# A two-layer transformer stack with two sorted mixtures of experts: register reads a quad ahead, and rows turned by transposing transfers

## The chip, the cores and the metric

One core of a Trainium2 chip runs the whole program in one launch. The metric is the device time of that launch in microseconds; the median of three runs is given.

## What is computed

The input `x` is 4 batches x 1024 tokens x 128 features, float32. Four sublayers follow each other, each adding to `x` what it makes of the normalised `x`: a gated scan along the sequence, a feed-forward with 8 experts of which each token uses one, an attention, and a feed-forward with 16 experts of which each token uses four. Cut to what matters here:

```
x = x + scan(_layernorm(x))
x = x + ffn0(_layernorm(x))    # E=8, F=512: h = relu(xn @ W1[e] + b1[e]);  y = (h @ W2[e] + b2[e]) * gate
x = x + attn(_layernorm(x))
x = x + ffn1(_layernorm(x))    # E=16, top 4, I=256: sum over 4 experts of
                               # (gelu(x @ w1[e] + b1[e]) @ w2[e] + b2[e]) * weight
```

## The kernel before

**Sorting.** Each feed-forward sorts its token rows by expert in HBM: GpSimd scatters rows with indirect transfers into a scratch tensor in which every tile of 128 rows belongs to one expert. Four tiles are a **quad** (512 rows). The expert number of each tile stands as an integer in SBUF (`tex` for the first feed-forward, `tex1` for the second). TensorE's sequencer reads it into a register (`values_load_multi_w_load_instructions`, lines 1446 and 1529) and works out the address of that expert's weights from it, with a few register operations ahead of the matmuls that use it. All products are made of float16 halves: `product` (lines 1378 to 1380) is hi x hi, hi x lo and lo x hi, and a bias row is added by one more matmul.

**First feed-forward.** 12 quads, from the functions `quad` on TensorE, ScalarE and VectorE. Float32 rows come in through `xs_t` (SyncE, line 455), are turned by four TensorE transposes (`turned`, line 1387), scaled by ScalarE (`features`, lines 691 and 694) and split by VectorE (line 1094); VectorE also makes the selector of the bias (line 1096). `hidden` makes a tile's 512 hidden values (4 x 4 matmuls), ScalarE and VectorE split them (lines 702 and 1117), and `output` (lines 1473 to 1476), two tiles later (`LAG = 2`), makes its result. Quads 2 to 9 run in a hardware loop of four rounds with two quads each, on TensorE, ScalarE and VectorE; there the waits and the place of the expert numbers are themselves worked out in registers. At its start a quad reads six numbers: those of its own four tiles and of the last two of the quad before, whose output is still to be made. So the reads begin at places 2, 6, 10 and so on of `tex`. Quad 0 reads four, from place 0, and a last read takes two.

**Second feed-forward.** 48 quads, written out in full. Sorted rows are float16, 128 values of the high part and 128 of the low part. SyncE's queue alternates, in this order: `rows_in(q)` (line 486, 256 KB into one of four rooms in `xs_t` and `wA`), then `rows_out(q - 3)` (line 493), which waits until VectorE has copied the result of quad q - 3 (line 1336). On TensorE a quad is:

```
experts = experts_of1(q * TB, TB)          # read four numbers
for pr in range(2):
    hidden1(q, pr, ...)                    # two tiles: 16 matmuls
    if pr == 0: turned1(q + 1, 1 - par)    # eight transposes, line 1524
    output1(q - 1, pr, ...)                # two tiles: 14 matmuls
```

ScalarE copies the turned rows out of PSUM into `xg1` (`features1`, line 732), a quad ahead of their use, and applies the Gelu twice per half quad (lines 739 and 741). VectorE makes the low half (line 1330), copies results (line 1336) and, from quad 22 on, adds gathered results to `x` (`combine`, line 1343). GpSimd scatters the rows of each batch (line 596) and gathers its results (line 607); a batch is 12 quads, and gathering may begin when its last quad is stored.

Of the kernel before, what the change touches and what calls it, by code (L numbers as in the profile page):

```python
# [22 lines left out]
P = 128  # L23
# [5 lines left out]
def build(nc, L0_attn_x, L0_attn_W, L0_ffn_Wr, L0_ffn_br, L0_ffn_ln_g, L0_ffn_ln_b, L0_ffn_W1, L0_ffn_b1,  # L29
# [4 lines left out]
    TB = 4  # L34
# [33 lines left out]
    with ExitStack() as ctx:  # L68
# [164 lines left out]
        def xn_tile(t):  # L233

            if t < GT:
# [13 lines left out]
        xs1_t = [room[:].rearrange("p q t n -> p (q t n)").bitcast(F16).rearrange("p (q t a n) -> p q t a n", q=2, t=TB, a=2)[:, k]  # L249
                 for room in (xs_t, wA_rows) for k in range(2)]  # L250
        xg1 = wB[:].rearrange("p a n -> p (a n)").bitcast(F16).rearrange("p (q a n) -> p q a n", q=2, a=2)
# [94 lines left out]
        xs1_tr = sem("xs1_tr")  # L346
        xg1_done = sem("xg1_done")
# [67 lines left out]
        def _(sp):  # L415
# [60 lines left out]
            def rows_in(q):  # L476

                b, k = q // QB, q % QB
                if k == 0:
                    sp.wait_ge(scattered1[b], 16 * JT * K1)  # L480
                if q == 2:
# [4 lines left out]
                sp.dma_start(xs1_t[q % XS1].rearrange("p t a n -> p t (a n)"),  # L486
                             xs1_dram[b][k * N:(k + 1) * N, :].rearrange("(t p) d -> p t d", p=P)).then_inc(in_xs1[q % XS1], 16)
# [129 lines left out]
        def _(act):  # L617
# [101 lines left out]
            quad(0, 0)  # L719
            quad(1, 1)  # L720
            with act.Fori(1, PAIRS - 1) as p:
                for par in range(2):
                    quad(p * 2 + par, par)
                    scaled_weights(p * 2 + par - 2)
            quad(QUADS - 2, 0)
            quad(QUADS - 1, 1, next_features=False)

            def features1(q, par):

                act.wait_ge(xs1_tr, q + 1)  # L730
                after(act, h1_mm, (q - 1) * 2)
                nc.scalar.copy(xg1[:, par].rearrange("p a n -> p (a n)"), ps[:, 0, :].bitcast(F16)).then_inc(xg1_done, 1)  # L732

            def quad1(q, par):
                for pr in range(2):
# [6 lines left out]
                    if pr == 0 and q + 1 < Q1:  # L742
                        features1(q + 1, 1 - par)

# [134 lines left out]
            features1(0, 0)  # L879
# [15 lines left out]
        def _(dve):  # L895
# [228 lines left out]
            quad(1, 1)  # L1124
            with dve.Fori(1, PAIRS - 1) as p:
                for par in range(2):
                    quad(p * 2 + par, par)
            quad(QUADS - 2, 0)
            quad(QUADS - 1, 1, next_features=False)
# [243 lines left out]
        def _(pe):  # L1373
# [105 lines left out]
            def quad(q, par, next_quad=True):  # L1479

                if isinstance(q, int) and q == 0:
                    experts = (None,) * LAG + experts_of(0, TB)
                else:
                    experts = experts_of(q * TB - LAG, LAG + TB)
                for t in range(TB):
                    if t == 1 and next_quad:
                        turned(q + 1, 1 - par)
                    hidden(q, t, par, experts[LAG + t])
                    if t >= LAG:
                        output(q, t - LAG, par, experts[t])  # L1490
                    elif not (isinstance(q, int) and q == 0):
                        output(q - 1, t + TB - LAG, 1 - par, experts[t])
# [5 lines left out]
            quad(0, 0)  # L1498
            quad(1, 1)
            with pe.Fori(1, PAIRS - 1) as p:  # L1500
                for par in range(2):
                    quad(p * 2 + par, par)
            quad(QUADS - 2, 0)
            quad(QUADS - 1, 1, next_quad=False)
            for t, expert in enumerate(experts_of(QUADS * TB - LAG, LAG)):
                output(QUADS - 1, TB - LAG + t, 1, expert)
# [9 lines left out]

# [251 lines left out]
```

## Time and profile before

| | |
|---|---|
| three runs | 802.5, 803.82, 805.35 us; median 803.82 us |
| the profiled execution | 805.28 us, of which the span of its instructions is 803.5 us |
| mean granted TensorE clock | 0.853 of full speed |
| busy share of the span | TensorE matmul 68%, VectorE 63%, ScalarE 51%, GpSimd 45% |
| first feed-forward (from its first matmul to its last output) | 132 to 246 us |
| gather, sum and attention | 247 to 490 us |
| second feed-forward | 495 to 754 us |
| last gather, sum and store | 754 to 803.5 us |

Engines in the rows: PE is TensorE's matmul side, PEld its weight loads, PEldq what its sequencer does itself (register reads and register arithmetic), DVE is VectorE, ACT ScalarE, POOL GpSimd, SP or SPq SyncE and its queue. A timeline row gives the start in us, the duration in us, the engine, the line, the operation, and in brackets the idle time before it with what ended it. TensorE's matmuls overlap; a 128x128 one is shown with some 0.22 us though the next may start 0.06 us later, so it is the starts that tell the pace. A row of waits gives the total in us, how often, and the longest. A row of one line's instructions gives the shortest, median and longest duration in ns, and the first and last start. A row of a stretch gives its length, the busy time of PE, PEld, DVE, ACT and POOL, the granted clock, the busy share of the DMA engines and GB/s. "issue" is time in which nothing that the profile shows was waited for.

### The profile page before, as it was taken

Reading aid. Unit: us, or ns where it says so; the run is one execution under the profiler, and the core shown is the slowest. Engines: PE = TensorE matmul, PEld = TensorE weight load, DVE = VectorE, ACT = ScalarE, POOL = GpSimd, SP = SyncE. Lnnn points to the kernel's source line nnn. Section 1 sums busy time; section 2 is a strip of 40 time slices with the busy share of each in tenths; the row PEclk is TensorE's granted clock in tenths of the full one; section 3 lists DMA queues with packets and bytes.
Section 4 is the critical chain, followed back from the end, with each engine's and each line's share of the span. In section 5 each row is a group of like instructions: output and inputs, shape, how many; then the busy total and the mean of one; then the engine's idle time right before and its main releaser. Section 6 shows DMA issues by size and latency. Waiting matters only on the chain.

```text
span 803.5 us, 18255 instructions
## 1 busy us (share of the span) xinstructions
PE 545.1 (68%) x6237; PEld 430.1 (54%) x6249; DVE 507.9 (63%) x1288; ACT 412.3 (51%) x714; POOL 361.2 (45%) x371
## 2 busy tenths in 40 slices
PE   2452914787882428897969685788999998988400
PEld 1221814677772213555637385677777777777300
DVE  4598992545557896869898928466334654666322
ACT  3672812444446436467656843866565656655100
POOL 3000067100704822222067677764777774275275
PEclk9775555999997558999989986999999999999855
DMA  8991017311311051000011121344555556455221
GB/s 246 409 419 50 0 42 256 110 53 54 105 40 53 26 163 47 1 2 1 1 40 51 62 77 51 113 140 129 145 156 154 154 154 168 118 159 155 86 65 52
DMA packets 96027, 86.52 MB, mean 108 GB/s; under 512 B 8944, under 2 KB 83392, under 8 KB 95952
## 3 DMA queue, kind: packets, MB, share of 16 engines
q1 hardware_dynamic: 85712, 64.48, 25.4%
q0 software_dynamic: 10240, 20.99, 8.9%
q8 instruction: 52, 0.85, 0.4%
q14 instruction: 23, 0.19, 0.1%
HBM read 39.31 MB, written 46.14 MB: 106 GB/s over the span
## 4 chain that ended last, share of the span: by engine, by line
PE 42%; DVE 21%; DMA 10%; issue 10%; POOL 9%; ACT 8%; SPq 0%; POOLq 0%; ACTq 0%; DVEq 0%
PE ps L1378 6%; DMA xs_t<-xs_scratch 5%; PE ps L1380 4%; PE ps L1379 4%; DMA wA<-xs_scratch 4%; POOL stage_b L607 4%; DVE h_parts L1287 3%; PE ps L1387 3%; PE ps L1524 2%; PE ps L1473 2%; PE ps L1565 2%; DVE x L1144 2%; POOL xs_scratch L561 2%; PE ps L1657 2%; PE ps L1549 2%
## 5 line engine op out<-in xcount | busy, mean ns | idle before, releaser
L1378 PE MATMUL ps<-wB,w_hi 128*128 128x128 f16 x576 | 131.8, 229 | 43.4 <-issue 13.7
L1330 DVE TENSOR_TENSOR h_parts<-h,h_parts 128x512 f16<-128x512 f32 x96 | 66.2, 691 | 111.4 <-ACT h_parts L741 92.5
L1379 PE MATMUL ps<-wB,w_hi 128*128 128x128 f16 x576 | 129.0, 224 | 0.0
L1380 PE MATMUL ps<-wB,w_lo 128*128 128x128 f16 x576 | 128.7, 223 | 0.0
L739 ACT ACTIVATE h<-ps 128x512 f32<-128x512 f32 x96 | 57.4, 598 | 93.9 <-PE ps L1549 93.3
L1378 PEld LDWEIGHTS ps<-wB,w_hi 128*128 x576 | 56.9, 99 | 63.1 <-issue 54.6
L1549 PE MATMUL ps<-sel,c_rows 128*128 128x128 f16 x384 | 85.1, 222 | 0.0
L1565 PE MATMUL ps<-w_parts,h_parts 128*128 x384 | 84.4, 226 | 0.1
L1566 PE MATMUL ps<-w_parts,h_parts 128*128 x384 | 82.2, 220 | 0.0
L1564 PE MATMUL ps<-w_parts,h_parts 128*128 x384 | 81.8, 224 | 0.0
L607 POOL DMA_INDIRECT stage_b<-ys_scratch,pos x64 | 61.4, 960 | 40.0 <-issue 38.4
L607 POOL DMA_INDIRECT stage_a<-ys_scratch,pos x64 | 60.7, 948 | 41.4 <-issue 41.4
L568 POOL DMA_INDIRECT h_parts<-ys_scratch,pos x32 | 30.6, 956 | 95.2 <-DMA ys_scratch<-ysb 86.0
L1117 DVE SCALAR_TENSOR_TENSOR s_lo<-ps,s_hi 128x512 f16<-128x512 f32 x48 | 33.1, 689 | 51.6 <-ACT s_hi L702 50.7
L561 POOL DMA_INDIRECT xs_scratch<-h,pos x16 | 17.0, 1065 | 98.5 <-DVE pos L1057 93.9
L702 ACT ACTIVATE s_hi<-ps 128x512 f16<-128x512 f32 x48 | 28.6, 595 | 63.0 <-PE ps L1460 63.0
L1379 PEld LDWEIGHTS ps<-wB,w_hi 128*128 x576 | 58.2, 101 | 0.2
L1380 PEld LDWEIGHTS ps<-wB,w_lo 128*128 x576 | 56.9, 99 | 1.6
L741 ACT ACTIVATE h_parts<-ps 128x512 f16<-128x512 f32 x96 | 56.9, 593 | 0.0
L596 POOL DMA_INDIRECT xs_scratch<-s_hi,pos x32 | 34.2, 1068 | 43.4 <-DVE pos L1259 34.0
L1657 PE MATMUL ps<-v_hi,stage_b 128*128 128x130 f16 x256 | 47.6, 227 | 7.5 <-DVE h_parts L1287 7.5
L732 ACT COPY wB<-ps 128x1024 f16<-128x1024 f16 x48 | 48.9, 1018 | 3.2 <-PE ps L1524 3.0
(287 smaller groups left out, 1883.3 us busy)
## 6 DMA issues: line engine op xcount, KB each, us to landing
xs_scratch<-ysb SPq DMA_DIRECT2D x30, 512.0 KB, 8.2
ys_scratch<-ysb SPq DMA_DIRECT2D x60, 256.0 KB, 2.4
xs_t<-xs_scratch SPq DMA_DIRECT2D x36, 256.0 KB, 3.1
wA<-xs_scratch SPq DMA_DIRECT2D x24, 256.0 KB
x<-in_L_attn_x_dram SPq DMA_DIRECT2D x4, 512.0 KB, 6.2
stage_a<-in_L_ffn_W_dram SPq DMA_DIRECT2D x1, 2048.0 KB, 8.4
stage_b<-in_L_ffn_W_dram SPq DMA_DIRECT2D x1, 2048.0 KB, 14.8
stage_a<-in_L_ffn_w_dram SPq DMA_DIRECT2D x1, 2048.0 KB, 10.4
```

Source lines behind the costliest of these rows:

```text
L607: nc.gpsimd.indirect_dma_start(yg1[b % 2][:, t, k, :], None, ys1_dram[b], bass.IndirectOffsetOnAxis(pos1[:, b, t * K1 + k:t * K1 + k + 1], ...
L739: nc.scalar.activation(h32[:, buf, :], ps[:, 2 + buf, :], ACT.Gelu, scale=1.0 / WS)
L741: nc.scalar.activation(h_hi[:, buf, :], ps[:, 2 + buf, :], ACT.Gelu, scale=1.0 / WS).then_inc(gelu1, 1)
L1330: TT(h_lo[:, buf, :], h32[:, buf, :], h_hi[:, buf, :], ALU.subtract).then_inc(lo1, 1)
L1378: mm(out, a[0], b[0], start=True, stop=False)
L1379: mm(out, a[0], b[1], start=False, stop=False)
L1380: return mm(out, a[1], b[0], start=False, stop=last)
L1549: ins = mm(o, c1_rows[:, c * P:(c + 1) * P], one_expert(q * TB + t), start=False, stop=True)
L1564: mm(o, h_hi[:, buf, cols], both[:, 0:P], start=c == 0, stop=False)
L1565: mm(o, h_hi[:, buf, cols], both[:, P:2 * P], start=False, stop=False)
L1566: mm(o, h_lo[:, buf, cols], both[:, 0:P], start=False, stop=False)
L1657: mm(o, ph, v_hi[:, kt, :], start=kt == 0, stop=False)
```

## The change

Two things. **Expert numbers.** The loops over quads 2 to 9 of the first feed-forward are written out on TensorE, ScalarE and VectorE. Each feed-forward reads the four numbers of quad q + 1 during quad q: in the first behind the four transposes of `turned` (before `hidden` of tile 1), in the second between `hidden1` of the first half and `output1`; the numbers of the quad before are kept in registers. **Rows.** In the second feed-forward two transposing transfers (`dma_start_transpose`, one for the high and one for the low part, 512 rows x 128 values each) bring a quad's rows turned into one of four rooms in `wB` and `wA`, from which `hidden1` reads them directly. The eight transposes, the copy of ScalarE (line 732) and their semaphores are gone. `rows_in` for quad q now waits until `hidden1` of quad q - 4 is done, and that of quad 0 waits for the attention's last use of `wA` and `wB`.

```diff
                 if q >= XS1:
-                    sp.wait_ge(xs1_tr, q - XS1 + 1)
-                sp.dma_start(xs1_t[q % XS1]..., xs1_dram[b][k * N:(k + 1) * N, :]...).then_inc(in_xs1[q % XS1], 16)
+                    sp.wait_ge(h1_mm, 2 * (q - XS1 + 1))
+                for a in range(2):
+                    sp.dma_start_transpose(xg1[q % XS1][:, a, :], xs1_dram[b][k * N:(k + 1) * N, a * D:(a + 1) * D]).then_inc(in_xs1[q % XS1], 16)
...
-            def features1(q, par):
-                act.wait_ge(xs1_tr, q + 1)
-                after(act, h1_mm, (q - 1) * 2)
-                nc.scalar.copy(xg1[:, par]..., ps[:, 0, :].bitcast(F16)).then_inc(xg1_done, 1)
...
-            def quad(q, par, next_quad=True):
-                if isinstance(q, int) and q == 0:
-                    experts = (None,) * LAG + experts_of(0, TB)
-                else:
-                    experts = experts_of(q * TB - LAG, LAG + TB)
+            def quad(q, par, before, experts):
+                coming = None
                 for t in range(TB):
-                    if t == 1 and next_quad:
+                    if t == 1 and q + 1 < QUADS:
                         turned(q + 1, 1 - par)
-                    hidden(q, t, par, experts[LAG + t])
+                        coming = experts_of((q + 1) * TB, TB)
+                    hidden(q, t, par, experts[t])
...
-            with pe.Fori(1, PAIRS - 1) as p:
-                for par in range(2):
-                    quad(p * 2 + par, par)
...
+            before, experts = None, experts_of(0, TB)
+            for q in range(QUADS):
+                before, experts = quad(q, q % 2, before, experts)
...
-            def quad1(q, par, before):
-                experts = experts_of1(q * TB, TB)
+            def quad1(q, par, before, experts):
+                coming = None
                 for pr in range(2):
                     hidden1(q, pr, par, experts[2 * pr:2 * pr + 2])
                     if pr == 0 and q + 1 < Q1:
-                        turned1(q + 1, 1 - par)
+                        if q + 1 == 2 * QB:
+                            pe.wait_ge(r_tex, 2 * B)
+                        coming = experts_of1((q + 1) * TB, TB)
```

## Rows read from the trace of the kernel before

**Rows 1.** The chain that ended last, in order of time, four pieces.

```profile
129.89 14.40 DMA xs_t<-xs_scratch
...
646.95 5.41 DMA wA<-xs_scratch
...
753.92 2.81 issue
...
795.66 2.44 DMA stage_b<-ys_scratch,pos
```

**Rows 2.** Waits of PE from 128 to 250 us, the first feed-forward.

```profile
PE ps L1378 <- issue: 10.1, 6, 2.1
PE ps L1378 <- DVE s_lo L1117: 7.3, 5, 1.6
...
PE ps L1473 <- issue: 0.6, 2, 0.4
```

**Rows 3.** Register reads: all of L1446, two single ones, and all of L1529.

```profile
L1446 PEldq TENSOR_LOAD <-tex x13: 520/1500/2057, 128.2 to 243.6; - x13
...
L1446 PEldq TENSOR_LOAD <-tex x1: 1937/1937/1937, 178.7 to 178.7; - x1
...
L1446 PEldq TENSOR_LOAD <-tex x1: 689/689/689, 243.6 to 243.6; - x1
...
L1529 PEldq TENSOR_LOAD <-tex x48: 327/331/861, 494.6 to 745.2; - x48
```

**Rows 4.** Quads 3, 4, 8 and 10 of the first feed-forward as stretches.

```profile
160.80:170.60 9.80, 7.62 (x104) 6.66 (x104) 5.18 (x10) 4.61 (x8) 0.00 (x0) 1.00 0.21 58
170.60:181.10 10.50, 9.01 (x104) 8.04 (x104) 5.08 (x10) 4.61 (x8) 0.00 (x0) 0.84 0.18 50
...
209.20:219.40 10.20, 8.69 (x104) 8.06 (x104) 5.18 (x10) 4.61 (x8) 7.76 (x9) 0.83 0.32 82
...
228.40:237.00 8.60, 7.29 (x104) 6.67 (x104) 4.97 (x10) 3.58 (x6) 0.00 (x0) 1.00 0.10 30
```

**Rows 5.** Timeline of PE in quad 4: end of tile 1's hidden, last output.

```profile
175.62 0.22 PE L1460 MATMUL ps<-wC,b_rows 128*128 128x128 f16 x1
...
179.55 0.22 PE L1474 MATMUL ps<-w_parts,s_lo 128*128 x1
```

**Rows 6.** Timeline of DVE, the selector made for quad 5.

```profile
178.58 0.48 DVE L1096 TENSOR_SCALAR wC<-texf,erow 128x512 f16 x1
```

**Rows 7.** Timeline of PE, quad 27 of the second feed-forward.

```profile
640.51 0.23 PE L1378 MATMUL ps<-wB,w_hi 128*128 128x128 f16 x1 [0.30 <-issue]
...
641.56 0.61 PE L1524 MATMUL ps<-ident,xs_t 128*128 128x128 f16 x8
...
642.00 0.22 PE L1564 MATMUL ps<-w_parts,h_parts 128*128 x1
...
642.93 0.23 PE L1378 MATMUL ps<-wB,w_hi 128*128 128x128 f16 x1
...
643.96 0.23 PE L1564 MATMUL ps<-w_parts,h_parts 128*128 x1
...
644.96 0.22 PE L1567 MATMUL ps<-c_rows,sel 128*128 128x128 f16 x1
...
645.51 0.23 PE L1378 MATMUL ps<-wB,w_hi 128*128 128x128 f16 x1 [0.33 <-ACT h_parts L741]
```

**Rows 8.** Timeline of SP: the loads for quads 28 and 29.

```profile
636.73 0.52 SPq L486 DMA_DIRECT2D xs_t<-xs_scratch  x1
...
641.88 0.51 SPq L486 DMA_DIRECT2D xs_t<-xs_scratch  x1
```

**Rows 9.** Who waited for the loads of line 486, 515 to 750 us.

```profile
PE ps L1524: 6.8, 9
```

**Rows 10.** The second feed-forward as a stretch, 620 to 650 us.

```profile
620.00:650.00 30.00, 28.06 (x407) 24.08 (x408) 19.44 (x42) 18.22 (x30) 21.71 (x24) 1.00 0.59 158
```

**Rows 11.** Timeline of POOL: first gathers of batches 1 and 2.

```profile
634.85 0.94 POOL L607 DMA_INDIRECT stage_b<-ys_scratch,pos  x1 [1.59 <-DMA ys_scratch<-ysb]
...
697.53 0.94 POOL L607 DMA_INDIRECT stage_a<-ys_scratch,pos  x1 [22.22 <-issue]
```

More of the change, by code:

```diff
@@ L718, in _ @@
             features(0, 0)
-            quad(0, 0)
-            quad(1, 1)
-            with act.Fori(1, PAIRS - 1) as p:
-                for par in range(2):
-                    quad(p * 2 + par, par)
-                    scaled_weights(p * 2 + par - 2)
-            quad(QUADS - 2, 0)
-            quad(QUADS - 1, 1, next_features=False)
-            def features1(q, par):
-                act.wait_ge(xs1_tr, q + 1)
-                after(act, h1_mm, (q - 1) * 2)
-                nc.scalar.copy(xg1[:, par].rearrange("p a n -> p (a n)"), ps[:, 0, :].bitcast(F16)).then_inc(xg1_done, 1)
+            for q in range(QUADS):
+                quad(q, q % 2, next_features=q + 1 < QUADS)
+                if 2 <= q < QUADS - 2:
+                    scaled_weights(q - 2)
             def quad1(q, par):
@@ L1123, in _ @@
             dve.wait_ge(zinit1, 16 * B * (SB // JT))
[L1124 to L1129, printed above, removed]
+            for q in range(1, QUADS):
+                quad(q, q % 2, next_features=q + 1 < QUADS)
             for pair in range(2):
@@ L1497, in _ @@
             turned(0, 0)
-            quad(0, 0)
-            quad(1, 1)
-            with pe.Fori(1, PAIRS - 1) as p:
[L1501 to L1506, printed above, removed]
+            before, experts = None, experts_of(0, TB)
+            for q in range(QUADS):
+                before, experts = quad(q, q % 2, before, experts)
+            for t in range(TB - LAG, TB):
+                output(QUADS - 1, t, 1, before[t])
             def turned_block(i, k):
@@ L1515, in turned_block @@
                 turn([xh[:, i % 2, t, :] for t in range(TB)], turn_bank(i, k), transposed)
-            def turned1(q, par):
-                pe.wait_ge(in_xs1[q % XS1], 16 * (q // XS1 + 1))
-                after(pe, xg1_done, q)
-                both = ps[:, 0, :].bitcast(F16)
-                for a in range(2):
-                    for t in range(TB):
-                        ins = nc.tensor.transpose(both[:, a * N + t * P:a * N + (t + 1) * P], xs1_t[q % XS1][:, t, a, :], ident16[:])
-                ins.then_inc(xs1_tr, 1)
             def experts_of1(tile, n):
@@ L1539, in hidden1 @@
                 if pr == 0:
-                    pe.wait_ge(xg1_done, q + 1)
+                    pe.wait_ge(in_xs1[q % XS1], 32 * (q // XS1 + 1))
                 after(pe, gelu1, q * 2 + pr - 3)
@@ L1725, in _ @@
             pe.wait_ge(r_cntread, B - 1)
[L1726 removed]
+            before, experts = None, experts_of1(0, TB)
             for q in range(Q1):
[L1728 to L1730 removed]
+                before, experts = quad1(q, q % 2, before, experts)
                 if q in (3, 4):
@@ L1740, in _ @@
             for pr in range(2):
-                output1(Q1 - 1, pr, 1, experts[2 * pr:2 * pr + 2])
+                output1(Q1 - 1, pr, 1, before[2 * pr:2 * pr + 2])
 _INS = ["L0_attn_x", "L0_attn_W", "L0_ffn_Wr", "L0_ffn_br", "L0_ffn_ln_g", "L0_ffn_ln_b", "L0_ffn_W1", "L0_ffn_b1",
```

30 lines of the change are left out of this document (9 added, 21 removed).

## The prediction

> **What bounds the kernel now.** The first view to read is the chain that ended last, in order of time [rows 1]. It tells four stages apart. Up to 144.3 us the first feed-forward waits for transfers: the load of quad 2 stands behind two weight loads of 2 MB each and takes 14.4 us, so what is saved ahead of it is given back there. From there to 246 us TensorE sets the pace. The attention hangs on the first feed-forward by its gather, and nothing of it is edited: it moves as a block. In the second feed-forward the chain goes to and fro between TensorE and the loads of line 486, and behind its last store stands a tail of fixed length: 2.8 us, 32 gathers, and the last landing at 798.1 us. So a microsecond taken from either feed-forward after 144.3 us is one off the end.
>
> The second view is the waits of TensorE in the first feed-forward [rows 2]. 17.4 us of idle time stand before line 1378, 11 times. No operand explains them: in quad 4 the selector for quad 5, the last thing that its first matmul needs, is ready at 178.58 + 0.48 = 179.06 us [rows 6], while TensorE issues its last output at 179.55 us [rows 5] and goes on only some 1.6 us later. The third view, what the sequencer does itself, names the cause [rows 3]: a read of six numbers takes 1.46 to 2.06 us (11 of the 13 reads of line 1446), and the sequencer does nothing else meanwhile. It works ahead of the array, though: the read of quad 5 began at 178.7 us, 0.85 us before that last output was issued. So a read costs only what it lasts beyond the array's backlog.
>
> The fourth view is one quad of the second feed-forward [rows 7]. From 640.51 to 645.51 us is 5.00 us, with 60 product matmuls and 8 transposes. Here the sequencer sets the pace: the second half's 14 output matmuls take 1.06 us (643.96 to the 644.96 us start of the last, plus 0.06), 0.076 each. Behind the transposes, which need no address worked out and let the sequencer get ahead, the same 14 take 0.93 us (642.00 to 642.93).
>
> **First feed-forward, part by part.** *Reads.* The duration isn't in proportion to the count: four numbers cost 0.52 us in quad 0 and 0.33 us as the median of 48 reads in the second feed-forward, two cost 0.69, six at least 1.46 [rows 3]. The four start at a multiple of four numbers, the two and the six don't. All reads after the change are of the cheap kind, so I take 0.33 to 0.52 us for each of twelve. Each stands behind four float32 transposes, at a place where the array has a backlog: the 0.85 us seen above is more than 0.52. So I cost it at nothing; without that cover it would be 0.5 x 10 = 5 us. The idle time that goes is 17.4 less 0.5 (quad 1, ahead of 144.3 us) plus 0.4 before the last outputs [rows 2]: 17.3 us. The Trainium skill ("Runtime: NRT & Kernel Launch", section Instruction fetch mechanics) puts a register load at about 200 ns per register. By it six would take 1.2 us and four 0.8, which the rows contradict both ways; at 0.8 us a read would still be just inside the backlog, and the sum would stay.
>
> *Loops.* Written out, the waits and places are constants. Quad 10, already so, keeps TensorE busy for 7.29 us; the six loop quads at full clock 7.38 to 7.62, the slowest being quad 3 [rows 4], 1.3 us more in all than six of quad 10. VectorE and ScalarE, at 5.2 and 4.6 us a quad, aren't near the bound, so nothing is gained from their loops. *Clock.* Quads 4 and 8 ran with a mean granted clock of 0.84 and 0.83, thus partly at 1.2 GHz, each behind an idle stretch, and were busy 9.01 and 8.69 us [rows 4]. If that goes with the idle time, 1.7 + 1.4 = 3.1 us come back. Bounds for the clock are 0 and 3.1. *What may be late next.* The selector was ready 3.2 us after the end of tile 1's hidden products (175.62 + 0.22 to 179.06); TensorE's own work between takes 3.7 us (to 179.55) [rows 5, 6]. The margin is some 0.5 us: the chain ScalarE, VectorE, TensorE comes close, but doesn't take the place of the read.
>
> Sum: 17.3 + 1.3 + 3.1 = 21.7 us if all works. I take 20, a little off for the thin margin. The low end is 13: a read of four that takes 1.46 us as the six did would leave 0.6 us beyond the backlog, ten times, and half the clock term.
>
> **Second feed-forward.** *Transposes.* They take 0.44 us (641.56 to 642.00), but the outputs behind them lose their head start of 1.06 - 0.93 = 0.13. With the small step between hidden and transposes this gives 0.37 us a quad (0.44 + 0.06 - 0.13): 47 x 0.37 = 17.4 us. Bounds: 0.29 if the sequencer needs more for the rest, 0.50 if nothing is lost: 13.6 to 23.5. *Reads.* 0.33 us moves from the quad's start to behind `hidden1`. There the sequencer has no backlog (it is slower than the array), so the stall moves and stays: I cost the move at nothing. Were it hidden, 47 x 0.33 = 15.5 us more would come; nothing in the trace gives it a cover. *ScalarE's copy* is some 1.0 us a quad on an engine that is busy 18.2 of 30 us [rows 10]: off the path. *Loads.* TensorE stood idle 6.8 us, 9 times, for loads that came late [rows 9]. The reason is the lead: the load of quad 28 is issued at 636.73 and turned at 641.56, 4.83 us later [rows 7, 8], and landings behind an issue run to 5.41 us [rows 1]. After the change a quad's rows are needed at its start instead of inside the quad before it: 645.51 - 636.73 = 8.8 us now, 8.0 at the new pace. So I add the 6.8 us. Sum: 17.4 + 6.8 = 24 us, the steady quad going from 5.0 to 4.6 us. *Rooms.* The new wait on `h1_mm` is met long before: queued ahead of it is a store whose data come after that `hidden1`. Quad 0's load now waits for the attention, which still leaves tens of microseconds. *GpSimd* gathers batch 1 from 634.85 and batch 2 from 697.53 us, after 22 idle us [rows 11]; a pace some 8% faster uses up part of that gap and none of the end's.
>
> **The transfer itself** has no row. Its bounds come from the plain load of the same bytes: below, nothing changes (4.8 to 5.4 us to landing, well inside 8.0); above, the two don't overlap, 2 x 4.8 = 9.6 us a quad. The DMA engines are busy 0.59 of the stretch [rows 10], so doubling what the loads take of them (less than half of that) still fits. I take a landing below 8 us.
>
> Total: 20 + 24 = 44. The sum is made against the profiled execution, 805.3 us, which is 1.5 us above the median; 803.8 - 44 = 760 us.
>
> **The rivals.**
>
> *A. The forecast.* Both parts work: 760, by itself 748 to 772. Chance 0.58.
>
> *B. One part gives little.* Either TensorE still stalls at the first feed-forward's reads (13 us or less there), or pairs of transfers land now and then beyond 8 us and give back some 10 us. 772 to 798, typically 780. For it: the margin of 0.5 us and the busy DMA engines. Chance 0.22.
>
> *C. The transposing transfers become the bound.* Place: `hidden1`'s wait on `in_xs1`. If the two of a quad move one after the other at the plain load's latency, a quad takes 9.6 us, the stage 48 x 9.6 = 461 instead of 257 us (495 to 752), and the kernel 803.8 + 204 - 20 = 988 us. It decides from the point where a pair takes (257 + 20) / 48 = 5.8 us of the queue: beyond that the kernel is slower than before. Against it: the plain loads and stores share the queue without such gaps. For it: nothing in the trace shows this kind of transfer. Chance 0.15. The Trainium skill ("VectorE: DVE Perf Modes", section The three transpose paths) has 1309 ns for 128x128 by the DMA crossbar and 390 ns by TensorE; eight blocks one after the other would be 10.5 us a quad, and the kernel at about 1030 us. Its page "Advanced Engine Details and Errata", section X-Bar Transpose (TRN2), has such transfers as fast as regular ones, which gives A. The trace's transposes start 0.055 us apart, so the first page's figure is no price of a stream on TensorE at least; what its other figure is worth no row shows.
>
> *D. No change that can be told from none*, between 0.3% to either side (801.4 to 806.2 us, about what a measurement of this kernel can tell): a pair at 5.7 us, by chance. 0.02. *E. Faster than A's range*, with the reads hidden in both stages: 745 or below. 0.03.
>
> **How the numbers follow.** Faster is A, B and E, 0.83; within 0.3%, D, 0.02; slower, C, 0.15. The range is A's with B's, 748 to 798, holding 0.80.
>
> **What would show it.** Reads of line 1446's successor: twelve, each 0.33 to 0.52 us, and no idle time over 0.3 us before the first hidden product of quads 2 to 11; a clock of 1.0 throughout; the stage from 144 us shorter by 20. In the second feed-forward: a quad of 4.6 us, its read behind the first 16 matmuls followed by an idle stretch of some 0.4 us, and no wait for line 486. Wrong would be idle time ended by the transfers into `wB` and `wA`, a quad above 5.0 us, or reads of 1.5 us.

## The result: 768.9 us, 35 us faster

The changed kernel takes 768.89 us (median of 4 runs, 766.5 to 772.07) against 803.74 us for the kernel before on the same chip (4 runs, 802.5 to 805.35): a ratio of 0.9568, 95% interval 0.9528 to 0.9607. The forecast was 760 us with a range of 748 to 798. The gain is 35 us where 44 were forecast. The two profiled executions differ by more, 805.3 to 766.5 us: that of before was among the slowest of its runs, that of after was the fastest. The stages below are read from these two, so they sum to 38.9 us of span (803.5 to 764.6) and not to 35.

The profile of the kernel after begins with its page, parts 1 and 2.

```profile
span 764.6 us, 17175 instructions
## 1 busy us (share of the span) xinstructions
PE 530.9 (69%) x5864; PEld 409.1 (54%) x5864; DVE 508.4 (66%) x1288; ACT 367.9 (48%) x666; POOL 364.3 (48%) x371
...
DMA  8992004723321060000011151475778979587221
```

TensorE's busy share is as before, the span is shorter, and the row of the DMA engines has risen to 7, 8 and 9 tenths in the last third, where the transposing transfers run.

**The chain that ended last.** It gives the marks between the stages: the last store of each feed-forward, and the tail.

```profile
228.75 2.27 DMA ys_scratch<-ysb
...
712.51 2.40 DMA ys_scratch<-ysb
714.91 2.82 issue
...
756.77 2.43 DMA stage_b<-ys_scratch,pos
```

In the chain of the kernel before the same two stores stand like this.

```profile
247.18 2.56 DMA ys_scratch<-ysb
...
751.66 2.27 DMA ys_scratch<-ysb
```

The first feed-forward ends 18.4 us earlier (20 forecast). The next mark is the first product of the second feed-forward, at 495.1 us before and 475.8 us after: the gather, the sum and the attention moved as a block and took 0.9 us less. From there to the last copy of a result it was 257.9 us (to 753.0) and is 238.1 us (to 713.8): 19.8 us, where 24 were forecast. The tail is the same to 0.3 us: the 2.82 us behind the last store answer to 2.81 [rows 1], and the last landing to 2.44.

**The register reads.** All reads of the first and of the second feed-forward, shortest, median and longest in ns, first and last start in us.

```profile
L1425 PEldq TENSOR_LOAD <-tex x12: 330/333/518, 128.6 to 213.7; - x12
...
L1493 PEldq TENSOR_LOAD <-tex x48: 328/332/365, 475.3 to 702.7; - x48
```

They answer to [rows 3]. Thirteen reads with a median of 1.50 us have become twelve with one of 0.33 us.

**TensorE's waits in the first feed-forward**, 128 to 232 us: the whole answer.

```profile
PE ps L1366 <- DMA xs_t<-xs_scratch: 23.3, 4, 19.0
PE ps L1357 <- DVE wC L1079: 3.0, 1, 3.0
PE ps L1577 <- DVE ysb L1091: 1.1, 1, 1.1
```

Nothing is left of the idle time of [rows 2]. What remains are loads: 19.0 us ahead of quad 0, as before (18.98), and three of them within the stage.

```profile
144.88 0.66 PE L1366 MATMUL ps<-ident,xs_t 128*128 128x128 f32 x4 [3.12 <-DMA xs_t<-xs_scratch]
...
198.25 0.66 PE L1366 MATMUL ps<-ident,xs_t 128*128 128x128 f32 x4 [0.75 <-DMA xs_t<-xs_scratch]
...
213.70 0.65 PE L1366 MATMUL ps<-ident,xs_t 128*128 128x128 f32 x4 [0.39 <-DMA xs_t<-xs_scratch]
```

The first stood there before too, with 1.39 us (at 144.33 us); it takes what was saved ahead of it. The other two are new.

**Stretches of the first feed-forward**, from one quad's four transposes to the next's: length, busy time of PE, granted clock, share of the DMA engines, GB/s. Of the kernel after, quads 2 to 4 of the stage's transposes:

```profile
144.88:153.56 8.68, 8.68 (x105) 0.80 0.26 71
153.56:160.70 7.14, 7.04 (x106) 1.00 0.27 76
160.70:168.08 7.38, 7.38 (x105) 1.00 0.27 73
```

From 153.56 to 213.70 us every stretch has a clock of 1.00. The one behind the wait of 3.12 us has 0.80 and is busy for 8.68 us, where its counterpart of before, behind 1.39 us of idle time, had 1.00 and 7.38 us.

**The second feed-forward**, 620 to 650 us, with columns as in [rows 10]:

```profile
620.00:650.00 30.00, 27.48 (x366) 22.09 (x365) 17.78 (x37) 13.58 (x26) 22.83 (x24) 1.00 0.86 180
```

ScalarE fell from 18.22 to 13.58 us, and the DMA engines rose from 0.59 to 0.86. The bytes rose much less, from 158 to 180 GB/s; what differs is the kind of packet. In this stretch the kernel after sends 7434 packets under 512 bytes, the kernel before 571. What the transfers cost SyncE stands in the rows of their line:

```profile
L484 SPq DMA_TRANSPOSE wB<-xs_scratch x48: 1141/1262/2611, 444.2 to 690.9; - x48
L484 SPq DMA_TRANSPOSE wA<-xs_scratch x48: 1197/1262/2701, 450.2 to 700.1; - x48
```

An issue of 1.26 us, twice a quad, against 0.52 us once [rows 8]. A quad leaves room for it.

**One quad of it.** The first and the last of four copies of results by VectorE (line 1315), one a quad:

```profile
600.22 0.68 DVE L1315 COPY ysb<-ps 128x512 f32<-128x512 f32 x1
...
614.83 0.68 DVE L1315 COPY ysb<-ps 128x512 f32<-128x512 f32 x1
```

The quad takes 4.87 us, (614.83 - 600.22) / 3, not 4.6. Taken over the 35 steps between the copies of quads 10 and 45, the median quad was 5.06 us and is 4.88. TensorE in the quad from 609.26 us:

```profile
609.26 0.23 PE L1357 MATMUL ps<-wA,w_hi 128*128 128x128 f16 x1
...
610.22 0.22 PE L1513 MATMUL ps<-sel,c_rows 128*128 128x128 f16 x1
610.83 0.23 PE L1528 MATMUL ps<-w_parts,h_parts 128*128 x1 [0.39 <-DVE ysb L1315]
...
611.93 0.23 PE L1357 MATMUL ps<-wA,w_hi 128*128 128x128 f16 x1
...
612.96 0.23 PE L1528 MATMUL ps<-w_parts,h_parts 128*128 x1
...
614.12 0.23 PE L1357 MATMUL ps<-wB,w_hi 128*128 128x128 f16 x1
```

The stall behind the first sixteen matmuls is 0.61 - 0.06 = 0.55 us. The read lies in it, and so does VectorE's copy of the quad before, which ends at 610.68 us. The waits of the whole stage (474 to 716 us) name the copy, and no transfer:

```profile
PE ps L1528 <- DVE ysb L1315: 12.5, 35, 0.5
PE ps L1357 <- DVE rank L1233: 4.6, 1, 4.6
PE ps L1528 <- DVE h_parts L1309: 2.3, 3, 1.3
PE ps L1528 <- issue: 1.8, 5, 0.4
```

### The profile page after: what moved, and what is told of

Its sections match the earlier page's. It is cut to its first block, busy times and chain, and to the rows that moved or that the text cites. A ratio compares the mean times of both kernels' runs of the same rounds, so it can differ in the third digit from the quotient of the medians.

```text
span 764.6 us, 17175 instructions
## 1 busy us (share of the span) xinstructions
PE 530.9 (69%) x5864; PEld 409.1 (54%) x5864; DVE 508.4 (66%) x1288; ACT 367.9 (48%) x666; POOL 364.3 (48%) x371
## 4 chain that ended last, share of the span: by engine, by line
PE 38%; DVE 26%; issue 12%; POOL 10%; ACT 9%; DMA 5%; POOLq 0%; SPq 0%; ACTq 0%; DVEq 0%
PE ps L1357 4%; POOL stage_b L604 4%; DVE h_parts L1266 4%; PE ps L1359 4%; DMA xs_t<-xs_scratch 4%; PE ps L1358 3%; PE ps L1529 3%; DVE ysb L1315 3%; PE ps L1366 3%; ACT h_parts L728 3%; PE ps L1528 3%; PE ps L1452 2%; PE ps L1623 2%; DVE x L1123 2%; POOL xs_scratch L558 2%
## 5 line engine op out<-in xcount | busy, mean ns | idle before, releaser
L1528 PE MATMUL ps<-w_parts,h_parts 128*128 x384 | 85.1, 225 | 16.8 <-DVE ysb L1315 12.5
L1357 PE MATMUL ps<-wB,w_hi 128*128 128x128 f16 x384 | 87.5, 228 | 7.7 <-DVE rank L1233 4.6
L1529 PE MATMUL ps<-w_parts,h_parts 128*128 x384 | 87.2, 227 | 0.3
L1358 PE MATMUL ps<-wB,w_hi 128*128 128x128 f16 x384 | 86.0, 224 | 0.0
L1359 PE MATMUL ps<-wB,w_lo 128*128 128x128 f16 x384 | 86.0, 224 | 0.0
L1530 PE MATMUL ps<-w_parts,h_parts 128*128 x384 | 84.0, 219 | 0.0
L604 POOL DMA_INDIRECT stage_a<-ys_scratch,pos x64 | 63.0, 985 | 31.6 <-issue 31.6
L558 POOL DMA_INDIRECT xs_scratch<-h,pos x16 | 17.0, 1064 | 98.9 <-DVE pos L1040 94.3
L1528 PEld LDWEIGHTS ps<-w_parts,h_parts 128*128 128x128 f16 x384 | 36.9, 96 | 29.7 <-issue 25.2
L1624 PE MATMUL ps<-v_lo,stage_b 128*128 128x130 f16 x256 | 48.7, 228 | 0.0
L1625 PE MATMUL ps<-v_hi,h_parts 128*128 128x130 f16 x256 | 48.6, 228 | 0.0
L1322 DVE SCALAR_TENSOR_TENSOR x<-stage_b,gate,x 128x128 f32<-128x128 f32 x64 | 22.2, 353 | 37.5 <-DMA stage_b<-ys_scratch,pos 35.8
## 6 DMA issues: line engine op xcount, KB each, us to landing
xs_scratch<-ysb SPq DMA_DIRECT2D x30, 512.0 KB, 10.5
stage_a<-in_L_ffn_w_dram SPq DMA_DIRECT2D x1, 2048.0 KB, 10.5
```

Source lines behind the costliest of these rows:

```text
L604: nc.gpsimd.indirect_dma_start(yg1[b % 2][:, t, k, :], None, ys1_dram[b], bass.IndirectOffsetOnAxis(pos1[:, b, t * K1 + k:t * K1 + k + 1], ...
L1357: mm(out, a[0], b[0], start=True, stop=False)
L1358: mm(out, a[0], b[1], start=False, stop=False)
L1359: return mm(out, a[1], b[0], start=False, stop=last)
L1528: mm(o, h_hi[:, buf, cols], both[:, 0:P], start=c == 0, stop=False)
L1529: mm(o, h_hi[:, buf, cols], both[:, P:2 * P], start=False, stop=False)
```

## The experiments

Ten kernels, in four groups. Where a ratio is given, it is to the kernel before on the same chip (medians of before there: 806.56, 805.38 and 804.1 us). Two numbers place a gain: the start of the last store of the first feed-forward, and the stretch between the first and the last of the 48 copies of results, which leaves out both ends of the second feed-forward.

| kernel | median us | ratio, 95% interval | last store, first | first to last copy, second |
|---|---|---|---|---|
| before | 803.74 | 1 | 247.18 | 245.8 |
| after | 768.89 | 0.9568 (0.9528 to 0.9607) | 228.75 | 227.7 |
| first part alone | 786.04 | 0.9767 (0.9725 to 0.9809) | 230.52 | 241.5 |
| second part alone | 788.41 | 0.9778 (0.975 to 0.9807) | 250.33 | 228.5 |
| loops written out | 798.76 | 0.9895 (0.9846 to 0.9945) | 244.71 | 242.0 |
| eight numbers, first | 798.07 | 0.9899 (0.987 to 0.9929) | 241.99 | 243.1 |
| read at the start | 770.91 | 0.9565 (0.9525 to 0.9604) | 230.91 | 230.0 |
| copy first | 769.65 | 0.955 (0.9522 to 0.9579) | 230.83 | 228.6 |
| both placings | 769.26 | 0.9555 (0.9524 to 0.9585) | 233.93 | 228.6 |
| eight numbers, second | 767.17 | 0.9533 (0.9503 to 0.9563) | 229.22 | 226.0 |
| fixed experts | 758.76 (one run) | | | 218.0 |
| one room | 956.26 (one run) | | 231.36 | 411.9 |

The fourth column must be read with care. The last store also moves with the load of quad 2, which no edit touches: that quad's transposes start at 144.33 us in the trace of the kernel before and at 144.88 to 147.72 us in all others. From there to the last store it is 102.9 us before and 103.8 with the second part alone, 97.7 with the loops written out, 94.3 with eight numbers, and 83.6 to 87.2 in the seven kernels with the changed first feed-forward (83.9 in the kernel after).

### The two parts, one at a time

The first kernel takes over the first feed-forward of the change alone, the second the second alone.

```diff
 first part alone (against before)
-                    experts = experts_of(q * TB - LAG, LAG + TB)
+                        coming = experts_of((q + 1) * TB, TB)
-            with pe.Fori(1, PAIRS - 1) as p:
+            for q in range(QUADS):
...
 second part alone (against before)
-                sp.dma_start(xs1_t[q % XS1]...
+                for a in range(2):
+                    sp.dma_start_transpose(xg1[q % XS1][:, a, :], ...
-                experts = experts_of1(q * TB, TB)
+                        coming = experts_of1((q + 1) * TB, TB)
```

> The first feed-forward's part alone: loops written out and numbers read a quad ahead; the second feed-forward as before. Theory of the sum: the two parts add, because the attention between them moves as a block. In the trace of the changed kernel the last store of the first feed-forward goes out 18.4 us earlier (228.75 against 247.18 us), so this kernel takes 803.7 - 18.4 = 785 us, and its second feed-forward lasts 257 us as before. Rival: the part gets its gain only together with the other; then it is within 5 us of 803.7 or the second feed-forward's length changes by more than 2 us.

> The second feed-forward's part alone: transposing transfers and the read a quad ahead; the first feed-forward looped and with six-number reads as before. Theory of the sum: the rest of what was measured, some 17 to 20 us, so 784 to 787 us; a steady quad of 4.87 us as in the changed kernel. Rival: the transfers disturb the rest (the attention, the gathers), and the gain is 5 us or less, or they profit from the other part, and it is over 25 us.

Measured: 0.9767 and 0.9778, that is 20.5 and 18.2 us, each against the kernel before on the same chip. The product of the ratios is 0.955, the whole change 0.9568: the parts add, and neither hides the other. In the first kernel's trace the reads are 328/332/652 ns and the last store of the first feed-forward starts at 230.52 us, 16.7 us earlier. Its second feed-forward, which was not edited, has 4.3 us less between first and last copy (241.5 against 245.8). That is more than the 2 us which the rival named as its sign, but the rival's other sign, a gain only with both parts together, is absent. The rows of waits say where most of it comes from.

```profile
PE ps L1511 <- DMA xs_t<-xs_scratch: 1.7, 3, 0.7
...
PE ps L1511 <- DMA wA<-xs_scratch: 0.6, 1, 0.6
```

2.3 us of late loads instead of 6.8 [rows 9]. With an unedited stage this changed from one kernel to the next (2.3, 2.7 and 3.8 us in this kernel and the two of the next section); why is not shown. In the second kernel the reads of the first feed-forward are again 517/1589/1947 ns, and the idle time before its hidden products is back:

```profile
PE ps L1365 <- issue: 9.5, 5, 2.1
PE ps L1365 <- DVE s_lo L1104: 6.8, 5, 1.5
```

### What makes a read dear: loops, count or place

One kernel writes out the three loops and keeps the reads of six numbers at the quad's start. The other keeps the loops and reads eight numbers from a multiple of four, of which six are used.

```diff
 loops written out (the same on ScalarE and VectorE)
-            with pe.Fori(1, PAIRS - 1) as p:
-                for par in range(2):
-                    quad(p * 2 + par, par)
+            for q in range(QUADS):
+                quad(q, q % 2, next_quad=q + 1 < QUADS)
...
 eight numbers in the first feed-forward
-                    experts = experts_of(q * TB - LAG, LAG + TB)
+                    experts = experts_of(q * TB - TB, 2 * TB)[TB - LAG:]
```

> The kernel before with its three loops written out and nothing else: a quad of the first feed-forward still reads six numbers at its start. Theory of the read: the idle time before a quad's first hidden product stays (some 1.3 to 1.7 us, ten times) and the kernel is only 1 to 4 us faster, 800 to 803 us (1.3 us of slower loop quads, perhaps some of the clock). Rival: the loop's register arithmetic and its branch are the cause; then the idle time goes and the kernel is 12 us or more faster.

> The kernel before, where each quad but the first reads eight numbers from a multiple of four (of which it uses the last six) instead of six from a place two behind one. Theory of the place: a read that starts at a multiple of four is moved in one piece per four numbers and takes 0.33 to 0.7 us instead of 1.46 to 2.06; ten reads save about 1 us each, and the kernel takes 790 to 795 us. Rival, the theory of the count: what costs is the number of registers; eight take 2 us or more, and the kernel is 3 to 8 us slower than before.

The reads of the kernel with loops written out:

```profile
L1438 PEldq TENSOR_LOAD <-tex x13: 587/1765/1942, 129.0 to 241.0; - x13
```

And those of the kernel that reads eight:

```profile
L1446 PEldq TENSOR_LOAD <-tex x13: 522/602/1004, 128.7 to 238.5; - x13
```

So it isn't the loop that makes a read dear, and not the number of registers: eight numbers from a multiple of four take 0.60 us in the median, six from elsewhere 1.46 to 2.06. Whole groups of four are cheap, and a second group adds a little (0.33 us for four). Whether it is the place that decides or a count which is a multiple of four stays open: the cheap reads had both, the dear ones neither, and no kernel read six from a multiple of four. The idle time before the hidden products follows. With six it is 13.4 us in 10 waits of up to 1.5 us, in the loop-free code too; with eight it is less than half of what it was before:

```profile
PE ps L1378 <- DVE s_lo L1117: 7.0, 8, 1.2
...
PE ps L1378 <- issue: 0.8, 2, 0.4
```

Even 0.60 us isn't hidden at a quad's start. The read of 205.80 us begins 0.27 us after the start of the last output's last matmul (205.53 us), so there is no backlog ahead of it, where the read at 178.7 us in the kernel before began 0.85 us ahead of that matmul. In the change a read stands behind four transposes, and no idle time follows. So the price of the read and its position both count; how much each is worth is not shown, since no kernel put a read of four numbers at a quad's start here.

From the transposes of quad 2 to the last store it is 5.2 us less with the loops written out and 8.6 us less with eight numbers. By the medians the two kernels are 7.8 and 8.5 us faster than the kernel before. Neither expectation met its number. Written-out loops were to give 1 to 4 us: the loop's share is larger, although its reads became longer (median 1.77 us against 1.50), and 3.8 us more lie in the second feed-forward, which wasn't edited and waits 2.7 us for loads instead of 6.8. Eight numbers were to give 790 to 795 us, some 9 to 14 us less than 803.7; it was 8.5 us less than the kernel before on its chip. The reads became 11.2 us shorter in all, and 9.6 us of idle time went.

### Where the stall of the second feed-forward hangs

Two kernels move one thing each against the kernel after: the read back to the quad's start, with the transposing transfers kept; and VectorE's copy ahead of the second low half.

```diff
 read at the start
             def quad1(q, par, before):
+                experts = experts_of1(q * TB, TB)
...
-                        coming = experts_of1((q + 1) * TB, TB)
...
 copy first (VectorE)
-                quad1(q, q % 2)
+                quad1(q, q % 2, (0,))
                 if q > 0:
                     output1(q - 1, 1 - q % 2)
+                quad1(q, q % 2, (1,))
```

> The changed kernel, where the second feed-forward reads a quad's four numbers at that quad's start again, as the kernel before did; transfers and first feed-forward as changed. Theory of the moved stall (the prediction's): the read stalls the sequencer 0.33 us wherever it stands, so the quad stays at 4.87 us and the kernel at 769 +- 2 us. Rival: reading ahead hides it, and this kernel is 48 x 0.33 = 16 us slower, 785 us.

> The changed kernel, where VectorE copies the result of quad q - 1 to SBUF before it makes the second low half of quad q instead of behind it. In the changed kernel that copy ends at 610.68 us and the output matmul that waits for it starts at 610.83, where the read's stall also ends (610.2 + 0.33 us, and the first matmul 0.3 us behind a read). Theory of the copy: it is the later of the two, and 0.1 to 0.2 us a quad go, 5 to 9 us in all. Theory of the read: without the copy the stall of the read still stands there, and the kernel is the same within 2 us.

Neither told from the kernel after: 0.9565 and 0.955 against 0.9568. Only the name of the wait changed. Read at the start:

```profile
PE ps L1357 <- ACT h_parts L728: 10.6, 33, 0.6
```

Copy first:

```profile
PE ps L1529 <- DVE h_parts L1309: 15.6, 41, 1.2
```

A wait in the rows is put down to what came last by the profile; with the copy out of the way the same half microsecond stands there, now under VectorE's low half. So two more kernels: both placings together, and the same with eight numbers read once in two quads.

```diff
 eight numbers (against the kernel with both placings)
-                experts = experts_of1(q * TB, TB)
+                experts = eight[(q % 2) * TB:(q % 2 + 1) * TB]
...
+                if q % 2 == 0:
+                    eight = experts_of1(q * TB, 2 * TB)
```

> The change with both placings of the two experiments before: TensorE reads the quad's four numbers at the quad's start, behind the outputs, and VectorE copies out the quad before ahead of the second low half. Each of the two alone left the quad at 4.8 to 4.97 us and only changed what the stall hung on. Theory one (TensorE's sequencer sets the pace, and the half microsecond in the middle of a quad is the read of 0.33 us or the wait for VectorE, whichever is left): with both moved, the wait in the middle goes and only the read at the start stays, so a quad takes 4.87 less 0.1 to 0.2 us and the kernel 5 to 9 us less than the changed one, 760 to 765 us. Theory two (the pace is by now that of the transfers, about 4.6 us a quad by the experiment without reads, and comes in as waits for wB and wA): 766 to 771 us, with over 5 us of waits for transfers in the second feed-forward.

> The same, and the second feed-forward reads eight numbers, from a multiple of eight, once in two quads: 0.60 us by the experiment that read eight in the first feed-forward, against two reads of 0.33 us. If a read costs what it lasts and no more, this gives 24 x 0.06 = 1.4 us, less than can be told from nothing. If each read also costs a fixed stall (in the run with the read at the start 0.58 us passed between the last output and the first hidden product, 0.25 more than the read itself), up to 24 x 0.3 = 7 us come off the run with both placings. If transfers are the bound by then, nothing.

Both placings: 769.26 us, none of the 5 to 9 us of theory one. The time lies in the range of theory two, but there is no wait for a transfer, so its mechanism falls as well. The stall in the middle of the quad did go, as theory one says (0.17 us instead of 0.61 between the start of the last hidden matmul and that of the first output). TensorE then takes 4.78 to 4.97 us a quad all the same, since the rest of the quad became longer. As I read it, the sequencer is slower than the array, so a place where the array waited was also a place where the sequencer caught up. The reads of the last kernel:

```profile
L1494 PEldq TENSOR_LOAD <-tex x24: 587/593/664, 476.8 to 700.2; - x24
```

And its quads, by VectorE's copies:

```profile
585.65 0.69 DVE L1315 COPY ysb<-ps 128x512 f32<-128x512 f32 x1 [1.59 <-PE ps L1532]
...
590.72 0.69 DVE L1315 COPY ysb<-ps 128x512 f32<-128x512 f32 x1 [1.51 <-PE ps L1532]
...
595.19 0.69 DVE L1315 COPY ysb<-ps 128x512 f32<-128x512 f32 x1 [1.14 <-PE ps L1532]
...
600.23 0.69 DVE L1315 COPY ysb<-ps 128x512 f32<-128x512 f32 x1 [1.39 <-PE ps L1532]
```

They alternate: 5.07, 4.47, 5.04 us; from 560 to 640 us between 5.04 to 5.26 and 4.40 to 4.54. That prices the terms of a quad: without a read 4.4 to 4.5 us, so the read of four numbers costs the quad some 0.4 us wherever it stands, and the read of eight some 0.65. The run as a whole is 2.1 us below both placings and 1.7 us below the kernel after, with intervals that overlap: nearer the 1.4 us expected of a read that costs what it lasts than the 7 us of a fixed stall. The stretch of copies is 2.6 us shorter than with both placings (226.0 against 228.6). It is the lowest median of the kernels that compute the reference, but not told from the kernel after.

### The two ends: no register work, and no lead

The first kernel takes tile number modulo 16 as the expert in the second feed-forward, a number that is fixed when the program is built: no reads, no register arithmetic. This changes what is computed (rows meet the wrong expert's weights); transfers, matmuls and everything else are the same. The second has one room for the turned rows instead of four, so that a quad's pair of transfers can only start when the quad before is through with its own.

```diff
 fixed experts
-                return nc.values_load_multi_w_load_instructions(
-                    tex1[0:1, ds(tile, n)], ...)[1]
+                return tuple((tile + i) % E1 for i in range(n))
...
 one room
-    XS1 = 4
+    XS1 = 1
```

> The changed kernel, where the second feed-forward uses expert (tile mod 16), fixed when the program is built, in place of the sorted tile's own: no read and no register arithmetic on TensorE in that stage, all else kept, so its output is another one. Theory of the sequencer: it bounds the quad of 4.87 us, of which 0.33 is the read and 8 x 0.087 + 16 x 0.046 = 1.4 us register arithmetic; without them 60 matmuls 0.056 us apart give 3.4 us, unless the DMA engines, busy 0.86 of 4.87 us, become the bound at 4.2 us; the kernel takes 735 to 745 us. Theory of the transfers or of VectorE: they already set the pace, and it stays above 4.7 us.

> The changed kernel with one room for turned rows instead of four: the transfers of quad q are issued when the hidden products of quad q - 1 are done, and nothing hides them. In the changed kernel those end 3.65 us into a quad, so a quad becomes 3.65 us plus the time from issue to landing of a pair (less the small gap that is left). If the two overlap as plain loads do, that time is 5 to 6.5 us and the quad 8.7 to 10 us (kernel 950 to 1015 us); if they move one after the other at the plain load's latency it is near 9.6 us and the quad 13 us (kernel 1160 us).

Fixed experts: 758.76 us, 218.0 us between first and last copy, a mean of 4.64 us a quad. Many quads take 3.2 to 3.4 us, others up to 8.9. The waits of the second feed-forward say why:

```profile
PE ps L1526 <- DVE h_parts L1309: 21.8, 14, 4.1
PE ps L1357 <- DMA wB<-xs_scratch: 11.4, 9, 2.0
PE ps L1357 <- DMA wA<-xs_scratch: 8.1, 8, 3.3
```

This is the first run in which TensorE waits often for the transposing transfers. But the larger row is VectorE's low half. 14.9 us of it, in nine waits, come from quad 22 on, where VectorE itself stands and waits for GpSimd's gathers, which the sums of `combine` need at fixed quads:

```profile
586.91 1.51 DVE L1322 SCALAR_TENSOR_TENSOR x<-stage_a,gate,x 128x128 f32<-128x128 f32 x4 [5.60 <-DMA stage_a<-ys_scratch,pos]
```

There are nine such waits of VectorE, 27.7 us in all. So the mean of 4.64 us is no bound of the transfers. Quads 10 to 21, ahead of the first sum, take 3.93 us (copies at 537.43 and 580.63 us), and there TensorE waits for the transposing transfers alone, 5.6 us in six waits. With the sequencer's work gone and nothing to wait for a quad takes some 3.3 us. So the sequencer sets the pace of 4.87 us in the kernel after. Behind it come the transfers, at 3.9 us at most, and the gathers where sums stand. The expected 735 to 745 us were not reached; the theory of the sequencer gave 3.4 us a quad and had only the transfers as a next bound, not the gathers.

One room: 956.26 us, 8.76 us a quad, as expected of two transfers that overlap. Here a pair is laid bare, from issue to use. SyncE:

```profile
605.47 2.43 SPq L484 DMA_TRANSPOSE wB<-xs_scratch  x2
```

TensorE:

```profile
609.74 0.28 PE L1357 MATMUL ps<-wB,w_hi 128*128 128x128 f16 x1 [3.38 <-DMA wB<-xs_scratch]
```

From the first issue to the first product is 4.27 us, 2.43 of them the issue of the two. Of 47 such pairs 46 took between 3.3 and 5.2 us, with a median of 4.07; for the other the rows give no issue of its own. But here the DMA engines are busy only 0.34 of the time. The traces also hold the times at which a transfer raises its semaphore, and the last of them tells the landing: a plain load of the second feed-forward in the kernel before took 3.9 us in the median and 5.9 at most, a pair in the kernel after 5.0 and 6.8. So under its own load a pair is about 1 us slower than the plain load, and still inside the lead of some 8 us.

## Why the prediction came out as it did

The time lay in the range and the mechanism of rival A was right in the main, but the forecast of 760 us was 9 us too low. In the profiled executions it was 38.9 us against 44; the other 4 us come from which executions were profiled, one of the longest of before and the shortest of after. By its own steps:

- **The reads of the first feed-forward.** Right: twelve reads of 0.33 to 0.52 us, idle time of 17.3 us gone, no wait for the selector. The kernel with eight numbers showed that whole groups of four are cheap, which the prediction had taken from three rows and put down to the place. That a read costs only what it lasts beyond the array's backlog fits the reads behind four transposes. But the 0.85 us of backlog came from one quad, and the kernel with eight numbers has a quad with none, where TensorE stands idle for 1.11 us around a read of 0.59. The low end of 13 us is a little lower than its terms give (21.7 - 6.0 - 1.6 = 14.1). Missed: the loads are late next. 0.75 + 0.39 = 1.1 us of new waits stand at the transposes of later quads, where the shorter quads leave a load less time; that its place in SyncE's queue, behind a store, adds to it is argued from the code and wasn't tried.
- **Loops and clock, 1.3 + 3.1 us.** Mis-sized. Nine stretches from transpose to transpose (144.33 to 230.34 us before, 144.88 to 213.70 after) were busy for 69.8 us and are for 67.6: 2.2 us instead of 4.4. "A clock of 1.0 throughout" held from 153.56 us on, and the eight stretches from there gave 3.5 us. The one ahead of them, behind the longer wait for quad 2's load, had 0.80 and was 1.3 us dearer than its counterpart. The prediction had said that what is saved ahead of that load is given back, but not that something of the clock goes with it. The loops were sized by busy time alone, at 1.3 us; written out by themselves they gave 5.2 us here, so part of what the prediction booked under the reads was the loops'.
- **The sum of the first feed-forward**: 20 forecast, 18.4 measured. It is 15.0 us of idle time and 2.2 us of busy time in these nine stretches and 1.8 us behind them, less 0.55 us that quad 2 starts later. It is one pair of executions: over the seven kernels that share the changed stage its length differs by 3.6 us.
- **The transposes of the second feed-forward, 47 x 0.37 = 17.4 us.** This is the step that failed by size. Before, a quad was 1.05 (hidden), 0.44 (transposes), 0.93 (outputs), 1.03, 1.06 and 0.49 us (the boundary with the read), 5.00 in all [rows 7]. After, from the rows above, it is 1.02, a stall of 0.55, 1.10, 1.03 and 1.16 us with the boundary in it, 4.86. Gone are the transposes' 0.44 and the boundary's 0.49; come are the stall of 0.55 and 0.17 of lost head start in the outputs, and the boundary keeps 0.1. So 0.14 a quad instead of 0.37, and 0.18 by the medians of 35 quads. The prediction took 0.13 for the head start, counted 0.06 us as saved between hidden and transposes that belongs to the pace of any matmul, and had no term for what the boundary keeps, so that the stall that goes (0.39) and the one that comes (0.55) don't cancel. Even its lower bound, 0.29, was too high. Terms taken from a row of a sequencer that is slower than the array don't subtract one by one: as these rows read, what the transposes cost they partly gave back as a start for the register work behind them.
- **The move of the read at nothing.** Right for the whole: with the transposing transfers, a read at the start, in the middle or both placings together gave the same time within 2 us. It costs the quad some 0.4 us, by the quads with and without a read. So the 0.16 us by which the two stalls differ belong to the transposes that went, not to the move.
- **The late loads, 6.8 us.** Right: no wait for line 484 is left (in two of the other kernels there is a single one, of 0.7 and 1.1 us). That the size varies from kernel to kernel (6.8, 3.8, 2.7 and 2.3 us) makes it a soft term, which the prediction took from one execution.
- **Not in the sum:** waits for ScalarE's copy of the turned rows. The edit deletes the copy, and I costed it as "off the path" by ScalarE's busy share. The waits of the kernel before have it from 500 to 750 us:

```profile
PE ps L1378 <- ACT wB L732: 4.8, 4, 2.1
```

  The four lie between 505 and 543 us, in the first quads and in one more, and are gone. So the second feed-forward adds up to 6.8 + 4.8 + 47 x 0.18 = 20.1 us, an estimate from the median quads, against 19.8 measured; the forecast had 6.8 + 17.4. The sum came as near as it did partly by luck: a term it had at nothing made up for more than half of what the quads fell short.
- **The price of a plain load**, "4.8 to 5.4 us to landing". 4.83 us was the time from an issue to the transposes that use the rows, at which nothing waited, and so no landing; the median landing was 3.9 us. Nothing of the sum hung on it, only the size of rival C.
- **Rival B** didn't occur: past 150 us TensorE waits for no transfer longer than 0.75 us, and the reads of the first feed-forward are hidden. **Rival C**, one pair after the other, is refuted: a pair of the kernel after lands in 5.0 us in the median, not 9.6, and in the kernel with fixed experts pairs follow each other at 3.93 us a quad and less. The Trainium skill ("VectorE: DVE Perf Modes", section The three transpose paths) has 1309 ns for a 128x128 block by the crossbar, an estimated 10.5 us a quad of eight blocks one after another; quads of 4.87 and 3.93 us contradict that as a price of a stream. Its page "Advanced Engine Details and Errata", section X-Bar Transpose (TRN2), has these transfers as fast as regular ones. The landing agrees roughly, 5.0 us against 3.9; the load on the DMA engines (0.59 to 0.86) doesn't.

## What to carry to other kernels

Where a sequencer sets the pace, price an edit by the whole period of the loop with and without the thing, and expect part of a removed instruction's time to come back as the sequencer's: here 0.44 us of transposes were worth 0.14 to 0.18. Look at whether a register read takes whole groups of four before you look at how many numbers it takes, and put it behind work that needs no addresses. When an engine's step is deleted, look for waits on it near the stage's start before calling it off the path; and when a transfer changes its kind, look at the share of the DMA engines and not only at the wait for it. When a mean pace is to show what bounds a stage, look at what each of its waits hangs on: here a mean of 4.64 us held 27.7 us of another engine's waits for gathers.

## What the runs showed of the hardware that was not expected

- A register read of four numbers from a multiple of four took 0.33 us, of eight 0.60 in the median, of six from elsewhere 1.46 to 2.06. Reading two numbers more than needed was 0.9 us cheaper by the medians (0.60 against 1.50).
- Two transposing transfers of 512 rows x 128 float16 values each landed 5.0 us behind the first issue in the median, where one plain load of the same bytes took 3.9; with the DMA engines busy only 0.34 they took about as long as the plain load, 4.27 us to the first use in the pair shown. Each holds SyncE for 1.26 us at its issue (0.52 for the plain one), and with packets under 512 bytes the DMA engines were busy 0.86 instead of 0.59.
- One stretch at a granted clock of 0.80 stood behind 3.12 us of idle time at 141.8 to 144.9 us, and none behind 1.39 us at the same place before. No rule comes out of that: in the kernel before, quads 4 and 8 had 0.84 and 0.83 [rows 4] behind 2.13 and 1.99 us of idle time, and the quad from 190.59 us had 1.00 behind 2.00 us. In the kernel after, the clock stayed at 1.00 behind the waits of 0.75 and 0.39 us.
